# A graph network's edges in chunks of 124 rows instead of 128

**Profiler page.** One profiled execution on the slowest core, in us unless ns is written; L12 is line 12 of the kernel. 1 busy time (PEld: TensorE's weight loads), 2 busy tenths in 40 slices (PEclk: granted clock), 3 DMA queues, 4 the chain that ended last, 5 costly groups with the idle time before them and its releaser, 6 DMA issues. The chain is left out here.

```text
span 11928.3 us, 232309 instructions
## 1 busy us (share of the span) xinstructions
PE 8100.5 (68%) x82262; PEld 6460.8 (54%) x82262; DVE 4309.3 (36%) x18178; ACT 2219.8 (19%) x5620; POOL 7860.5 (66%) x8150
## 2 busy tenths in 40 slices
PE   5999999999899998999989999811111111111112
PEld 4999999999666665666666666511111111111111
DVE  7777777777422222222222222222222222222222
ACT  3555555555100000000000000000000000000000
POOL 3444444444477776777777777677777777777776
PEclk8999999999899998999999999855555555555555
DMA  2444444444599997999989999711111111111111
GB/s 99 155 156 156 155 156 154 150 153 155 187 296 297 297 295 232 296 297 295 296 253 296 296 296 296 217 38 38 38 38 38 38 38 38 38 38 38 39 39 39
DMA packets 1141811, 1929.36 MB, mean 162 GB/s; under 512 B 164004, under 2 KB 1119859, under 8 KB 1121068
## 3 DMA queue, kind: packets, MB, share of 16 engines
q1 hardware_dynamic: 880501, 1717.33, 42.7%
q0 software_dynamic: 259872, 200.52, 8.3%
q10 hardware_dynamic: 790, 2.55, 0.1%
HBM read 1500.59 MB, written 419.16 MB: 161 GB/s over the span
## 5 line engine op out<-in xcount | busy, mean ns | idle before, releaser
L573 POOL DMA_INDIRECT rows<-h_rows,src_idx x7968 | 7652.8, 960 | 3175.0 <-issue 2387.6
L736 PE MATMUL bank<-arena,h_sb 128*48 128x224 f32 x21168 | 4081.9, 353 | 87.7 <-DMA arena<-dense 87.7
L600 PE MATMUL bank<-select,rows 128*48 128x64 f32 x15936 | 1407.4, 258 | 3463.3 <-DVE acc L613 2374.8
L736 PEld LDWEIGHTS bank<-arena,h_sb 128*48 128x48 f32 x21168 | 2577.7, 123 | 1435.5 <-DMA arena<-dense 88.2
L600 PEld LDWEIGHTS bank<-select,rows 128*48 128x48 f32 x15936 | 1302.4, 155 | 3598.5 <-issue 3520.5
L1005 ACT ACTIVATE arena<-bank 128x392 f32<-128x392 f32 x2016 | 1636.0, 931 | 1208.7 <-PE bank L991 1204.6
L584 DVE TENSOR_SCALAR select<-iota_now,dst_w 128x64 f32<-128x64 f32 x7968 | 1727.4, 313 | 120.4 <-issue 79.4
L1015 PE MATMUL bank<-arena,h_sb 128*48 128x56 f32 x28224 | 1592.2, 216 | 0.5 <-DVE acc L1027 0.4
L1015 PEld LDWEIGHTS bank<-arena,h_sb 128*48 128x48 f32 x28224 | 1475.4, 125 | 87.6 <-issue 6.4
L976 DVE TENSOR_SCALAR arena<-iota,arena 128x128 f32<-128x128 f32 x4032 | 1422.6, 354 | 116.4 <-issue 110.8
L613 DVE TENSOR_TENSOR acc<-acc,bank 48x64 f32 x996 | 212.7, 214 | 3304.5 <-PE bank L600 2915.5
(11 more groups left out here) (113 smaller groups left out, 760.7 us busy)
## 6 DMA issues: line engine op xcount, KB each, us to landing
arena<-dense SPq DMA_DIRECT2D x1512, 784.0 KB
dense<-arena SPq DMA_DIRECT2D x144, 2744.0 KB
rows<-h_rows,src_idx POOLq DMA_INDIRECT x7968
arena<-edge_attr SPq DMA_DIRECT2D x402, 192.0 KB, 2.4
h_rows<-h_sb SPq DMA_DIRECT2D x10, 1176.0 KB
x_sb<-x ACTq DMA_DIRECT2D x1, 2058.0 KB
out<-x_sb SPq DMA_DIRECT2D x2, 1029.0 KB
arena<-dst SPq DMA_DIRECT2D x3, 512.0 KB
```

The source lines that it names most:

```text
L573: pool.indirect_dma_start(rows[:, r, j, :], None, h_dram[:, :], bass.IndirectOffsetOnAxis(ap=src_idx[:, r, j:j + 1], axis=0),).then_inc(ga ...
L600: last = pe.matmul(bank[0:D, 0:WINDOW], rows[:, r, j, :], select[:, r % SELECTS, j, :], start=(j == 0), stop=(j == CHUNKS - 1))
L736: last = pe.matmul(banks[4][0:D, 0:WIDE], h_sb[:, b * LOW + l, :], piece[:, l, :, :], start=(b == 0 and l == 0), stop=(b == PIECES - 1 and ...
```

**Timings so far.**

- time, median of 3 runs: 11,910.51 us (11,908.45 to 11,914.3)
- the profiled execution's own time: 11,930.12 us
- its span in the trace: 11,928.3 us
- TensorE (PE) busy: 8100.5 us, 68%
- VectorE (DVE) busy: 4309.3 us, 36%
- ScalarE (ACT) busy: 2219.8 us, 19%
- GpSimd (POOL) busy: 7860.5 us, 66%
- indirect DMAs of `rows` (L573): 7968, 7652.8 us busy

**Computes.**

```python
def spmm(h):                       # one weighted sum over all edges
    return segment_sum(edge_weight[:, None] * h[src], dst, num_segments=12500)

h = maximum(layernorm(x), 0); x = x + relu(segment_sum(edge_weight[:, None] * (h @ w)[src], dst) + b)
h = maximum(layernorm(x), 0); x = x + spmm(h)
h = maximum(layernorm(x), 0); x = x + spmm(spmm(h))
h = maximum(layernorm(x), 0)
x = x + (1 + eps) * h + segment_sum(relu(h[src] + edge_attr), dst, num_segments=12500)
```

**Patch.** A chunk has 124 rows (partitions) instead of 128, so a super-chunk has 992 edges. The tables of edges, the gathered rows, the selection matrices and the features have 124 partitions. The number of rounds goes from 101 to 104, full super-chunks from 402 to 415 (rest 820 edges). The dense part still serves 256 super-chunks, so its sparse companion has 40 rounds instead of 37; the building sum gets a loop on ScalarE that stages the rounds behind the last tile.

```diff
@@ -31,7 +31,8 @@
     P = 128
     CHUNKS = 8
-    SUPER = CHUNKS * P
+    EDGE_ROWS = 124
+    SUPER = CHUNKS * EDGE_ROWS
...
-        edge_w = sb("edge_w", [P, S, CHUNKS])
-        edge_ends = sb("edge_ends", [P, S, 2, CHUNKS], int16)
+        edge_w = sb("edge_w", [EDGE_ROWS, S, CHUNKS])
+        edge_ends = sb("edge_ends", [EDGE_ROWS, S, 2, CHUNKS], int16)
...
-        features = arena[:, 0:RING * CHUNKS * D].rearrange("p (r j d) -> p r j d", r=RING, j=CHUNKS)
+        features = arena[0:EDGE_ROWS, 0:RING * CHUNKS * D].rearrange("p (r j d) -> p r j d", r=RING, j=CHUNKS)
...
-        src_idx = sb("src_idx", [P, RING, CHUNKS], int32)
-        dst_w = sb("dst_w", [P, RING, 2, CHUNKS])
-        rows = sb("rows", [P, RING, CHUNKS, D])
+        src_idx = sb("src_idx", [EDGE_ROWS, RING, CHUNKS], int32)
+        dst_w = sb("dst_w", [EDGE_ROWS, RING, 2, CHUNKS])
+        rows = sb("rows", [EDGE_ROWS, RING, CHUNKS, D])
         SELECTS = 2
-        select = sb("select", [P, SELECTS, CHUNKS, WINDOW])
+        select = sb("select", [EDGE_ROWS, SELECTS, CHUNKS, WINDOW])
...
-                            wide = edge_attr[0:FULL * SUPER, :].rearrange("(s p j) d -> s p j d", p=P, j=CHUNKS)
+                            wide = edge_attr[0:FULL * SUPER, :].rearrange("(s p j) d -> s p j d", p=EDGE_ROWS, j=CHUNKS)
...
                     evict_tile(act, BLOCKS - 1, last=True)
+                    with act.Fori(BLOCKS, GATHER_ROUNDS - 1) as i:
+                        for r in range(RING):
+                            stage_next(act, i, r, FIRST)
```

More of the change, by code:

```diff
@@ L113, in gnn_kernel @@
         acc = sb("acc", [D, ACC])
-        iota_now = sb("iota_now", [P, WINDOW])
+        iota_now = sb("iota_now", [EDGE_ROWS, WINDOW])
         base_now = sb("base_now", [1, S], int32)
@@ L157, in prepare @@
             assert cut[0] <= ARENA
-            turned = [banks[i][:, 0:HALF * P].rearrange("p (j s) -> p j s", j=HALF) for i in range(2)]
+            turned = [banks[i][0:EDGE_ROWS, 0:HALF * P].rearrange("p (j s) -> p j s", j=HALF) for i in range(2)]
             turned_ends = banks[2][:, 0:3 * P].rearrange("p (i s) -> p i s", i=3)
@@ L425, in _ @@
                     def _(pool):
-                        pool.tensor_copy(iota_now[:, :], iota[:, 0:WINDOW])
+                        pool.tensor_copy(iota_now[:, :], iota[0:EDGE_ROWS, 0:WINDOW])
                         pool.tensor_copy(base_now[:, :], base_row[:, :])
@@ L690, in _ @@
                                     e0, e1 = FULL * SUPER, FULL * SUPER + REST_P * CHUNKS
[L691 to L695, removed]
+                                    if REST_P:
+                                        sp.dma_start(slot[0:REST_P, :, :], edge_attr[e0:e1, :]
+                                                     .rearrange("(p j) d -> p j d", j=CHUNKS)).then_inc(part_loaded, 16)
+                                    if REST_J:
+                                        sp.dma_start(slot[REST_P:REST_P + 1, 0:REST_J, :], edge_attr[e1:E, :]
+                                                     .rearrange("(p j) d -> p j d", p=1)).then_inc(part_loaded, 16)
+                                    sp.wait_ge(part_loaded, 16 * ((REST_P > 0) + (REST_J > 0)))
                                 sp.sem_inc(features_loaded[r], 16)
```

**Forecast.** Pool's gathers were taken to bound the dense and last sums, TensorE nearly level in the dense ones; 480 us for four sums plus 123 us for the last gave +603 us, 12,510 us, range 11,200 to 12,620.

**Effect.** The edit cost 25.7% of the run time.

The changed kernel takes 14,969.7 us (median of 3 runs, 14,969.46 to 14,972.75) against 11,910.51 us before: a ratio of 1.2569, 95% interval 1.254 to 1.2597, slower by 3059 us. The forecast was 12,510 us with a range up to 12,620; the direction was right, the size was five times too small. The profiled execution's span is 14,967.6 us.

What follows compares the result with a forecast made beforehand.

Steps and rivals of the forecast that it cites:

- Pool's gathers set the pace where the change acts: Three dense sums: 1184 gathers fill 1485 us, TensorE nearly level at 99% busy; last edge sum: 3232 gathers fill about 4150 us.
- 96 more gathers in each of five sums, none of them covered, +603 us: Four sums with dense blocks: 96 x 1.25 us each, 480 us; last edge sum: 96 x 1.284, 123 us.
- the building sum has slack for its gathers: Stage building the dense blocks: Pool has slack, but its three more rounds come uncovered behind the last tile.
- A gather of 124 rows costs what one of 128 does, 1.25 us from one to the next: Pool's gathers: cost hardly goes by rows, since 112 rows take 942 to 956 ns against 960; 1.25 us kept.
- If 124 rows go to fewer engines, Pool has less to write and the kernel is faster, 11,415 us: Rival, given a third: gather interval 1.00 us, last sum -822 us, three dense sums +79 each, building +88.

**Why the prediction had the direction and missed the size.**

**The cause.** A gather of 124 rows costs Pool 1.28 us where one of 128 costs 0.94. The rows are dealt out to the largest number of DMA engines, up to 16, that divides them: 128 gives 16 engines 8 rows each, 124 gives only 4 engines 31 each. Pool's time goes by the length of one engine's list. The packets of the trace, counted by size, give 16 lists of 8 rows for each gather before, and after 4 lists of 31 rows beside 12 lists of 31 elements of 4 B. The Trainium skill, "DMA: Bandwidth & Descriptors", in the passage "How many engines (k)", has the largest divisor up to 16; the packets agree, with 4 engines for 124 rows and 15 for 120. What a list's length costs Pool was measured by gathers of eight row counts in one kernel (medians of the 444 gathers of each count in its dense sums; its packets fit all eight divisions):

| rows | engines x rows by the divisor | Pool, us |
|---|---|---|
| 112 | 16 x 7 | 0.93 |
| 128 | 16 x 8 | 0.97 |
| 120 | 15 x 8 | 0.98 |
| 126 | 14 x 9 | 1.00 |
| 125 | 5 x 25 | 1.20 |
| 124 | 4 x 31 | 1.27 |
| 123 | 3 x 41 | 1.42 |
| 127 | 1 x 127 | 2.55 |

**The split of the 3059 us.** With the gathers alone put back to 128 rows, in the layout of 124, the kernel took 12,503.8 us. So the three more rounds in each of five sums cost 596 us (over the 11,907.5 that the old kernel took beside it), and the dearer gathers 14,969.7 - 12,503.8 = 2466 us. The two parts add up to 3062 because the old kernel measured 3 us less beside this run than beside the changed kernel. By the starts of the first and last gather of each sum in these two traces, the 2466 us are 40 in the building sum, 3 x 429 in the dense sums (1600.7 to 2029.9 us each) and 1140 in the last sum (4250.0 to 5389.9 us). In the other direction, with gathers of 124 rows alone in the old layout, the time was 14,209.7 us, 2302 over the kernel before.

**Pool's gathers set the pace where the change acts: right.** After the change a dense sum lasts 1280 gathers at 1.59 us, and TensorE, busy for 1600 of 2032 us, waits for rows.

**96 more gathers in each of five sums, none of them covered, +603 us: right.** The 124-row layout with gathers of 128 rows measured +596. By the starts of the first and last gather, 118 of it are in the building sum, 3 x 120 in the dense sums and 105 in the last, where 123 had been forecast. That the building sum has slack for its gathers held as well: of 1280 dearer gathers there, only the tail behind the last tile showed, 40 us.

**A gather of 124 rows costs what one of 128 does, 1.25 us from one to the next: wrong, and this is the step that failed.** It was read from gathers of 112 rows, at 942 and 956 ns against 960 for 128. Both counts are multiples of 16, so this pair says nothing of a count that isn't. And a difference was in them: their means mix in stalls, while undisturbed gathers in the old timeline take 0.92 or 0.93 us at 112 rows and 0.94 or 0.95 at 128. That is some 15 ns for one row more in each engine's list. For a list of 31 instead of 8 this gives 23 x 15 = 345 ns, 1.29 us a gather; measured are 1.28. Over 16 rows the difference looks like nothing, but it belongs to one row of a list. (The pair isn't quite alike: the 112-row gathers of the old kernel move rows of 256 B, not 192. Between gathers of 192 B rows alone, 0.945 us at lists of 8 and 1.284 us at lists of 31, the slope is 14.7 ns for a row.)

**If 124 rows go to fewer engines, Pool has less to write and the kernel is faster, 11,415 us: wrong way round.** The divisor was named, with 4 engines, but the price was taken to fall with the number of engines. The packet counts show lists for all 16, each as long as the longest. The text said that fewer engines could also make a gather dearer, but gave no time for it and left the range to end at 12,620; 3840 gathers in the dense sums, 3328 in the last and 128 in the building sum's tail, 7296 in all, at the 0.34 us that a gather took more are 2481 us; on top of the forecast 12,510 that makes 14,990 us in all, against 14,970 measured.

**What stays open.** Whether the filler elements themselves cost Pool the time, or only the list's length, isn't separated: in every gather that was run the lists of all 16 engines are equally long, by the packets. And 120 rows cost 0.97 us against 0.94 for 128 in kernels where all gathers are alike, at the same 8 rows an engine; what adds the 0.03 us wasn't tried. Nor was a row of another size than 192 B tried with a list longer than 8.

**What to carry to other kernels.**

Where Pool's indirect DMAs set the pace, choose the row count by its largest divisor up to 16 and look at rows per engine, not at rows: 128 rows as 16 x 8 cost 0.94 us, 124 as 4 x 31 cost 1.28, 127 as 1 x 127 cost 2.55 (all with rows of 192 B). If fewer rows are needed, pad the index table and gather 128: that alone took 2466 us off the changed kernel. A price read from a near neighbour holds only if the neighbour is divided up in the same way, and it is best read from undisturbed single instructions, since a mean with stalls hid a difference of 15 ns that was worth 345.

**What the hardware showed beyond that.**

Dearer Pool gathers also hold up VectorE. Its selection of 128 x 64 took 313 ns in the mean before, and 375 ns with nothing changed but the gathers' rows (124). With gathers of 128 rows in the 124-row layout it was back at 314 ns. In the changed kernel an instruction that the change doesn't touch went from 354 to 391 ns, shown here before and after:

```profile
L976 DVE TENSOR_SCALAR arena<-iota,arena 128x128 f32<-128x128 f32 x4032 | 1422.6, 354 | 116.4 <-issue 110.8 <-PE bank L991 3.8 <-ACT arena L965 1.5
...
L979 DVE TENSOR_SCALAR arena<-iota,arena 128x128 f32<-128x128 f32 x4032 | 1564.8, 391 | 119.2 <-issue 106.0 <-PE bank L994 11.3 <-ACT arena L968 1.5
```

The instructions do not all get slower. The median of this one is 335 ns before and 334 after. It depends on when it starts. Those that started in the first 400 ns of a Pool gather took 334 or 335 ns in the median, in both kernels. Those that started 400 to 500 ns into a gather of 128 rows took 557 ns, and those that started 600 to 700 ns into one of 124 rows took 722; both ended some 50 ns after the gather did (the gathers took 0.945 and 1.28 us). So it looks as if an instruction that reaches into the later part of a gather is held until the gather ends. Over 60 ns more than the median was taken by 11% of them before and by 18% after. With chunks of 120 rows, 0.97 us a gather, it was only 6%, and the mean fell to 344 ns, so the gather's length is not all that counts.

It cost nothing here that could be seen: VectorE is busy for 31% of the span, and the building sum's gathers ended only 40 us later than with full gathers, about what the 96 to 128 dearer gathers of its tail account for (33 to 44 us).
